# Two of the four small transfers of a step's minus maxima issued by ScalarE instead of SP

### What is the reference?

```python
def attn(x, q, k, v):                       # both layers: 16 heads of 16, 4 x 1024 tokens
    scores = jnp.einsum('bhqd,bhkd->bhqk', q, k) * 16 ** -0.5
    scores = jnp.where(allowed, scores, -jnp.inf)   # layer 0: causal, window 64; layer 1: causal
    weights = jax.nn.softmax(scores, axis=-1)
    out = jnp.einsum('bhqk,bhkd->bhqd', weights, v)
    return out.transpose(0, 2, 1, 3).reshape(b, l, d) @ wo + bo

for layer in (0, 1):
    h = layernorm(x) * (1 + ca) + sa
    x = x + ga * attn(...)                   # layer 0: q and k with rmsnorm, layer 1: with rope
    h = layernorm(x) * (1 + cb) + sb
    x = x + gb * mixture_of_8_experts(h)     # top 2 of 8
return x
```

### What does the change do?

ScalarE issues two of the four transfers (part p = 0, for both groups) right behind its copy to nmp, and SP issues the other two (p = 1) where it issued all four. The first step's four are issued by ScalarE, as before. The condition on which PE begins a step, all four landed, stays.

```diff
--- before.py
+++ after.py
@@ -818,11 +818,11 @@
                 vsrc = self.v_d[layer][bass.ds(b * L, L), bass.ds(hg * (HG * 2 * HD), HG * 2 * HD)].rearrange("(t p) n -> p t n", p=P)
                 sp.dma_start(V4[par][:, :, :, :].rearrange("p t h e -> p t (h e)"), vsrc).then_inc(kq_in[par], 16)
 
-            def send_max(eng, par, s):
+            def send_max(eng, par, s, parts):
 
                 eng.wait_ge(nmp_ready, s + 1)
                 for r in range(2):
-                    for p in range(2):
+                    for p in parts:
                         row = r * GROUP + KROWS + p
                         eng.dma_start(Qs[par][row:row + 1, :, :].rearrange("a h (i q) -> a (h i) q", q=P), nmp[2 * TPB * r:2 * TPB * (r + 1), p, :]).then_inc(max_in[par], 16)
 
@@ -1015,6 +1015,7 @@
                         act_sums(act, s, 0)
                     if ahead > 0 and u == copy_at:
                         act_nm(act, s + 1, bank_s(hg, ("nmT", 0)))
+                        send_max(act, (hg + 1) % SETS, s + 1, (0,))
 
             with nc.Block() as block:
                 @block.gpsimd
@@ -1053,12 +1054,12 @@
                                 load(sp, SETS - 1, b, SETS - 1)
                             else:
                                 load(sp, hg - 1, b + 1, hg - 1)
-                            send_max(sp, (hg + 1) % SETS, s + 1)
+                            send_max(sp, (hg + 1) % SETS, s + 1, (1,))
                             sp.wait_ge(pv_done, NV * s + NV)
                             sp.sem_inc(step_over, 1)
                     load(sp, SETS - 1, B - 1, SETS - 1)
                     for s in range(STEPS - SETS, STEPS - 1):
-                        send_max(sp, (s + 1) % SETS, s + 1)
+                        send_max(sp, (s + 1) % SETS, s + 1, (1,))
 
                 @block.tensor
                 def _(pe):
@@ -1119,7 +1120,7 @@
                         for r in range(2):
                             act.dma_start(Ks[i][r * GROUP + KROWS:r * GROUP + KAUG, :, :].rearrange("a h n -> a (h n)"), self.dram["c_aug"]).then_inc(aug_in, 16)
                     act_nm(act, 0, 0)
-                    send_max(act, 0, 0)
+                    send_max(act, 0, 0, (0, 1))
 
                     def turn(b, last):
                         for hg in range(SETS):
```

### What did one profiled run look like?

One profiled execution on the slowest core, in us unless ns is written; L12 is line 12 of the kernel. 1 busy time (PEld: TensorE's weight loads), 2 busy tenths in 40 slices (PEclk: granted clock), 3 DMA queues, 4 the chain that ended last, 5 costly groups with the idle time before them and its releaser, 6 DMA issues. The chain is left out here.

```text
span 2416.8 us, 51721 instructions
## 1 busy us (share of the span) xinstructions
PE 1864.4 (77%) x14364; PEld 1232.4 (51%) x14365; DVE 1600.5 (66%) x4407; ACT 1104.8 (46%) x2280; POOL 1066.1 (44%) x1147
## 2 busy tenths in 40 slices
PE   4995988755788999999597899988988232068894
PEld 1773444454677999999353222333225231057774
DVE  3654778477356676767495898889854785247774
ACT  1662555443553444444253277667674342123331
POOL 0443878402753544454266022222220233757875
PEclk8996677775668999999798599999997555589997
DMA  4234445020753443443434222222100113556676
GB/s 148 96 127 150 140 148 149 17 89 2 256 181 84 73 73 71 73 74 65 121 139 159 82 72 72 72 73 86 59 2 16 50 35 117 174 112 118 120 123 135
DMA packets 189567, 238.72 MB, mean 99 GB/s; under 512 B 27356, under 2 KB 148356, under 8 KB 188836
## 3 DMA queue, kind: packets, MB, share of 16 engines
q1 hardware_dynamic: 147524, 157.99, 21.2%
q0 software_dynamic: 41568, 78.74, 15.6%
q10 hardware_dynamic: 320, 0.16, 0.0%
HBM read 135.78 MB, written 104.69 MB: 100 GB/s over the span
## 5 line engine op out<-in xcount | busy, mean ns | idle before, releaser
L1011 ACT ACTIVATE a_probs<-a_pst 128x512 f32<-128x512 f32 (+3 forms) x928 | 419.6, 527 | 236.4 <-PE a_pst L863 235.3
L1913 POOL DMA_INDIRECT x_d<-x_res,m_rowid x156 | 255.5, 1638 | 237.6 <-DVE x_res L2026 186.1
L1947 PE MATMUL m_ph<-m_zh,m_w 128*128 128x256 f16 x2808 | 321.5, 274 | 24.9 <-DVE m_zh L2039 24.5
L1961 PE MATMUL m_py<-m_w,m_zh 128*128 x2808 | 319.3, 273 | 0.3 <-DVE x_res L2023 0.2
L1947 PEld LDWEIGHTS m_ph<-m_zh,m_w 128*128 x2808 | 272.1, 98 | 68.1 <-issue 35.5
L957 POOL TENSOR_SCALAR_AFFINE_SELECT a_probs<-a_probs 128x512 f32<-128x512 f32 x256 | 162.4, 634 | 294.2 <-ACT a_probs L1011 293.0
L1961 PEld LDWEIGHTS m_py<-m_w,m_zh 128*128 128x128 f16 x2808 | 269.5, 98 | 34.4 <-issue 1.9
L875 PE MATMUL a_pacc<-a_probs,a_V 128*32 128x128 f32 (+5 forms) x2688 | 267.4, 474 | 12.9 <-POOL a_probs L959 6.0
L863 PE MATMUL a_pst<-a_Qs,a_Ks 50*128 50x192 f16 (+5 forms) x1344 | 229.9, 316 | 59.9 <-ACT a_probs L1011 33.4
L840 PE MATMUL a_pmx<-a_Ks,a_Qs 48*128 48x192 f16 (+4 forms) x1280 | 237.1, 330 | 44.6 <-DMA a_V<-v_d 33.5
L923 DVE TENSOR_REDUCE a_mx<-a_pmx 128x1 f32<-128x512 f32 (+2 forms) x320 | 197.1, 657 | 37.6 <-PE a_pmx L840 22.9
(11 more groups left out here) (216 smaller groups left out, 3048.9 us busy)
## 6 DMA issues: line engine op xcount, KB each, us to landing
xs_d<-a_zero POOLq DMA_DIRECT2D x26, 780.0 KB, 4.2
m_zh<-xs_d SPq DMA_DIRECT2D x78, 260.0 KB, 4.2
v_d<-p_vt SPq DMA_DIRECT2D x16, 1024.0 KB, 4.6
parts_d<-p_part SPq DMA_DIRECT2D x64, 256.0 KB, 2.6
a_V<-v_d SPq DMA_DIRECT2D x32, 512.0 KB, 3.8
a_Qs<-parts_d SPq DMA_DIRECT2D x192, 64.0 KB, 2.3
a_Ks<-parts_d SPq DMA_DIRECT2D x192, 64.0 KB, 2.2
x_d<-x_res SPq DMA_DIRECT2D x8, 1024.0 KB, 6.6
```

The lines of the kernel that those rows point to most:

```text
L1011: nc.scalar.activation(probs[:, (hg * NV + v) % NPB, h:h + per, q0:q1], src, ACT.Exp, scale=HD ** -0.5 / QK_SCALE ** 2).then_inc(exp_done, 1)
L1913: pool.indirect_dma_start(self.x_d[:, :], bass.IndirectOffsetOnAxis(ap=rowid[:, j, 0, a:a + 1], axis=0), y[:, j % 2, a, :], None, compute_ ...
L1947: mm = nc.tensor.matmul(ph[:, (G * par + g) % 4, q * ROWS:(q + 1) * ROWS], self.w1[:, bass.ds(e, 1), c, wp, m * P:(m + 1) * P].rearrange(" ...
L1961: mm = nc.tensor.matmul(py[:, a, 0:D], hh[:, par, m, hp, a * P:(a + 1) * P], self.w2[:, bass.ds(e, 1), m, wp, :].rearrange("p a n -> p (a ...
```

### How long did it take before?

| | before |
|---|---|
| median of 3 runs | 2422.76 us |
| profiled execution | 2418.9 us |
| span of its profile | 2416.8 us |
| PE busy | 1864.4 us (77%) |
| VectorE busy | 1600.5 us (66%) |
| ScalarE busy | 1104.8 us (46%) |
| GpSimd busy | 1066.1 us (44%) |
| exponentials, L1011 | 419.6 us in 928 instructions |

### Did it help?

Slower: a run takes 1.8% more time than it did.

The changed kernel took 2458.73 us (median of 4 runs, 2456.33 to 2474.93) against 2419.61 us for the kernel before (median of 4): ratio 1.018, 95% interval 1.0138 to 1.0222. Beside other runs of the kernel before it was measured again with a ratio of 1.0134 (1.0103 to 1.0165). It is slower by 32 to 39 us.

The account below looks back on a forecast made before the run. PE's wait for the rows was taken to bound layer 0's attention, not layer 1's. Layer 0 gains about 10 us, layer 1 loses 6 us: net 4 us of 2422.8 us, so 2418 us, 8 times in 10 between 2406 and 2433 us.

Parts of the forecast that it names:

- the sum: Both attention layers: layer 0 gains about 10 us, layer 1 loses 6 us, net about 4 us of 2422.8 us.
- the gain of about 10 us: Layer 0: 15 x (1.2 - 0.4) = 12 us, reduced to about 10 us as some waits are shorter.
- the price, put at 12 us: ScalarE, both attention layers: about 0.4 us lost in each of 30 steps; layer 1's share is 6 us.
- the wait in layer 0: PE waits for the four rows of minus the maxima: 20.2 us, about 1.4 us in each of 15 steps.
- The wait that goes: Layer 0: issuing the last transfer 1.2 to 1.5 us earlier covers nearly all of PE's wait for the rows.
- The price: ScalarE, between copy and next exponentials: two issues at 615 ns, some 1.3 us with the copy's wait, in 30 steps.
- The slack: ScalarE's idle time behind that place, waiting for PE: 1.08 us in layer 0 and 0.83 us in layer 1.
- The strongest way to the other side: Delayed exponentials hold PE's banks: 30 steps lose 1.2 us, 36 us against 20 us gained, about 2438 us; no separate chance.

### Why was the prediction wrong?

The prediction was 2418 us, in a range up to 2433 us; the time was 2458.73 us. The main cause is the pause of ScalarE at the one place where it was put. The two issues wait for ScalarE's own copy, so nothing else can run on it meanwhile, and the exponentials start 1.9 to 2.0 us after the start of the copy (of the turned maxima to nmp) instead of 0.27 us. These exponentials free the PSUM banks that PE's next scores need. A kernel that left all four transfers with SP, but held ScalarE there as long with an idle activation, took 2474.5 us against 2425.97 us. The same two transfers issued by ScalarE two exponentials later took 2422.4 us against 2418.08 us. Both terms of the sum went wrong: the gain of about 10 us was not there, and the price, put at 12 us, was about 39 us.

Point by point:

- **With two transfers left to SP the last one is issued 1.2 to 1.5 us earlier, and that covers nearly all of the wait in layer 0.** The first half is right: the last issue began 1.5 us earlier after the copy. The second half failed. The forecast took the 1.9 us from issue to landing, a median over both layers, as fixed. In layer 0 a load of 512 KB was issued just ahead of the rows, and in each of the twelve steps with it the last row landed 0.4 to 1.1 us behind that load, in both kernels: 4.68 us after the start of the copy before, 4.54 us after the change. The forecast saw loads of queries and keys ahead of the rows; the one right ahead of them was that of the values, issued at 302.73 us in the step that it read. PE's matmuls and weight loads waited 28.7 us for the rows before and 6.7 us after, but the forecast got this wait right by luck, for the split alone did not take it away: with the two transfers issued by ScalarE two exponentials later 25.8 us of it stayed, and with all four left to SP and ScalarE only held up it was 11.5 us. PE came later, so it waited less for the same rows.
- **The wait that goes is gained, 1.2 us a step, some 10 us in all.** Nothing was gained. Without the pause the split took 2422.4 us against 2418.08 us. With only two rows sent in each step and no work added to ScalarE, the kernel took 2421.1 us against 2418.08 us, ratio 1.0006 (0.999 to 1.0022); there too the rows landed no earlier and 22.2 us of the wait stayed. What earlier rows would bring is open. In seven steps late in layer 0 of that kernel GpSimd was busy for 83% and VectorE for 82% of the time, so another wait might take over.
- **The price is 1.3 us a step on ScalarE.** Too small. The interval from copy to exponentials grew by 1.65 us in layer 1 and by 1.72 us in layer 0. Two issues beside SP's took 1.41 us, and the end of the copy had to be waited for, which the exponentials had not done. The Trainium skill, DMA: Bandwidth & Descriptors, section "Issuing engines are not separate DMA queues", says that issuing from several engines saves only the sequencers' time to initiate the transfers, which it calls usually small beside the transfer. The trace agrees that this time is what is moved: an issue took 582 ns on SP and 609 ns on ScalarE, and landing 2.1 us. Here those 609 ns stood in front of work.
- **About 0.8 to 1.1 us of the pause falls into idle time, 0.4 us a step is lost, 12 us in 30 steps.** This is the term with the largest error: attention grew by 38.8 us. The slack is about right for layer 1 at full clock: 0.76 us more of pause cost nothing there (27.90 us a step against 27.93), and 1.65 us cost 0.71 us a step, which leaves 0.94 us of slack. With the pause at its true length the same sum would have given about 0.8 us a step instead of 0.4. For layer 0 one step was taken for all: it showed 1.08 us of idle time, and another step there shows 0.35 us.
- **The clock of TensorE.** It was no term of the sum. In layer 1 the same 2873 matmuls took 20.8 us longer, with the granted clock at 0.93 instead of 0.97. Of layer 1's 25.5 us, 10.7 us are lost in the steps' length at full clock and 14.8 us come with falls to the lower level. The Trainium skill, TensorE: Matmul & The Clock Gate, section "What's actually happening", describes a gate that passes the clock at half or full rate by how busy the engine was of late. The windows of one step agree: 1.00 while PE was busy for 1.91 of 2 us, then a stretch with 1.42 of 2 us, then 0.50 for some 6 us.
- **The strongest way to the other side.** The prediction named it: if the idle time behind the copy is no slack because PE waits for the banks, the time is about 2438 us, from 36 us of loss less 20 us of gain. The direction and the chain were right, the time 20 us too low, since there was no such gain. That its 36 us of loss lie near the measured 39 us is luck: they are 1.2 us in each of 30 steps, where layer 0 lost 0.9 us and layer 1 1.7 us a step, the latter mostly with the clock's falls.

Three things stay open. The cost does not grow evenly with the pause: an idle activation of 1.38 us cost 19 us, and one of 1.59 us cost 49 us. The profiled runs of both took 226.4 and 226.5 us from the first to the last copy of layer 0, and 452.9 and 468.3 us in layer 1, with full-clock steps of 28.5 us in both, and the clock was low there for 75.9 and 106.3 us. So the difference between these two runs goes with the clock's falls; why 0.2 us brings so many more is not shown. Next, the changed kernel was 16 us faster than the idle activation that held the exponentials up as long, and where these 16 us lie is not shown. And how much of layer 0's 13.3 us is clock (its granted clock, as a mean over the 15 steps, fell from 0.74 to 0.69) and how much waiting was not separated either.

### What carries over to other kernels?

Before a transfer is given to an engine that computes, look at what stands behind it in that engine's order and who waits for that: an issue of 0.6 us that waits for the engine's own last result empties the engine, while one placed behind work already handed over runs beside it. Before counting on an earlier issue, look at what is under way when the transfer lands: behind a load of 512 KB, rows issued 1.5 us earlier landed at nearly the same time. A wait that gets shorter is no proof that what was waited for came sooner; measure the landing against the operation that feeds it. And where PE runs near full clock with short gaps, price a new gap with the clock in mind: here, in layer 1, the falls cost more than the gaps (14.8 us against 10.7 us).

### What did the runs show of the hardware that was not expected?

- ScalarE's issuing of a transfer can overlap its computing. Behind exponentials already handed over, an issue of 0.51 us ran from 390.52 us while exponentials ran from 390.39 and 390.76 us. Behind its own copy, the engine stood for 1.62 us.
- Two issues took 1.41 us on ScalarE and 1.14 us on SP when both began at 394.62 us.
- Small transfers issued earlier, or half as many of them, did not land sooner while a load of 512 KB issued ahead of them was under way: the time from the last issue to the last landing grew from 2.0 to 3.4 us (medians of twelve steps) when the last issue came 1.5 us earlier, from the other queue too. With no load under way a transfer of the changed kernel landed 1.7 us after its issue on SP and 1.9 us on ScalarE (438.4 to 443.4 us).
- A step of layer 1 with two falls of the clock took 33.4 us, one without any 28.64 us. So a fall, with the clock low for 6.8 us each time, costs as an estimate (33.4 - 28.6) / 2 = 2.4 us there, more than three times the 0.71 us that the pause costs a step at full clock.
